# Sorted expert layer: item pipeline two deep, six weight slots, counts earlier, own row buffer for the second group, clearing after the stores

**Trace summary.** One profiled execution on the slowest core, in us unless ns is written; L12 is line 12 of the kernel. 1 busy time (PEld: TensorE's weight loads), 2 busy tenths in 40 slices (PEclk: granted clock), 3 DMA queues, 4 the chain that ended last, 5 costly groups with the idle time before them and its releaser, 6 DMA issues.

```text
span 564.8 us, 8178 instructions
## 1 busy us (share of the span) xinstructions
PE 485.8 (86%) x2852; PEld 342.3 (61%) x2852; DVE 318.5 (56%) x871; ACT 274.9 (49%) x488; POOL 114.2 (20%) x141
## 2 busy tenths in 40 slices
PE   5937867779698999999999997999999998879980
PEld 4837757657444455555589775545565553659970
DVE  5343644446667877775345377877788663402223
ACT  4533433334344656667654644556656556105550
POOL 6153002100408211120010000011111005231551
PEclk9969989988788999999999999999999999999995
DMA  8859104200720000001000000000000001630003
GB/s 313 334 143 280 44 15 166 59 15 15 263 81 1 1 1 1 1 16 61 0 1 1 2 0 1 0 2 0 2 1 0 1 1 43 285 99 10 14 21 116
DMA packets 22567, 33.99 MB, mean 60 GB/s; under 512 B 2349, under 2 KB 18344, under 8 KB 21760
## 3 DMA queue, kind: packets, MB, share of 16 engines
q1 hardware_dynamic: 20192, 28.46, 15.0%
q0 software_dynamic: 2336, 5.02, 2.7%
HBM read 24.91 MB, written 9.85 MB: 62 GB/s over the span
## 4 chain that ended last, share of the span: by engine, by line
issue 67%; PE 19%; DVE 5%; DMA 3%; DVEq 2%; ACT 1%; POOL 1%; SPq 1%; another core or an unknown queue 0%; POOLq 0%; ACTq 0%
PE PS L663 4%; PE PS L785 3%; PE PS L794 3%; PE PS L655 3%; PE PS L646 2%; DVE work L1214 2%; DVEq L1163 2%; PE PS L390 1%; DMA xT_yT<-xT_dram 1%; DVE x_tok L1492 1%; POOL x_pairs L1588 1%; PE PS L703 1%; DVE mx L1315 1%; DVE wc_late L1164 1%; DMA wc_late<-x_pairs 1%
## 5 line engine op out<-in xcount | busy, mean ns | idle before, releaser
L1315 DVE TENSOR_REDUCE mx<-PS 128x1 f32<-128x512 f32 x256 | 164.7, 685 | 46.2 <-PE PS L487 43.6
L925 ACT ACTIVATE wc_late<-PS 128x1024 f32<-128x1024 f32 x128 | 124.0, 1022 | 59.1 <-PE PS L504 58.7
L487 PE MATMUL PS<-Kp,Qs 128*128 128x512 f32 x256 | 99.9, 451 | 10.3 <-DVE mx L1315 8.4
L487 PEld LDWEIGHTS PS<-Kp,Qs 128*128 128x128 f32 x256 | 45.9, 194 | 76.5 <-DVE mx L1315 46.4
L504 PE MATMUL PS<-Qm,Kp 128*128 128x512 f32 x256 | 76.9, 422 | 0.8 <-DVE Qm L1327 0.6
L519 PE MATMUL PS<-wc_late,v_c 128*16 128x512 f32 x512 | 67.6, 600 | 0.7 <-issue 0.7
L504 PEld LDWEIGHTS PS<-Qm,Kp 128*128 128x128 f32 x256 | 47.9, 195 | 18.6 <-ACT wc_late L925 3.8
L1610 POOL CAST Kp<-Ks 32x512 fp32r<-32x512 f32 x40 | 24.4, 610 | 136.0 <-ACT Ks L904 134.1
L1164 DVE COPY wc_late<-wa 128x1028 f32 x28 | 19.5, 697 | 41.4 <-PE PS L663 33.8
L1038 ACT ACTIVATE work<-PS,late 128x160 f32<-128x160 f32 x64 | 20.0, 398 | 34.4 <-PE PS L785 30.3
L1228 DVE SCALAR_TENSOR_TENSOR x_tok<-PS,cw,x_tok 128x128 f32<-128x128 f32 x64 | 18.0, 344 | 31.0 <-PE PS L754 31.0
(11 more groups left out here) (269 smaller groups left out, 724.8 us busy)
## 6 DMA issues: line engine op xcount, KB each, us to landing
wa<-wa_dram SPq DMA_DIRECT2D x8, 514.0 KB, 9.7
wa<-wc_dram SPq DMA_DIRECT2D x2, 2048.0 KB, 14.0
wc_late<-wc_dram SPq DMA_DIRECT2D x2, 2048.0 KB, 10.6
sel<-sel_dram POOLq DMA_DIRECT2D x2, 1024.0 KB, 5.8
wb<-wb_dram SPq DMA_DIRECT2D x1, 2048.0 KB
y_pairs<-work SPq DMA_DIRECT2D x28, 64.0 KB, 1.5
wc_late<-x_pairs SPq DMA_DIRECT2D x6, 256.0 KB, 2.9
late<-late_dram SPq DMA_DIRECT2D x1, 1508.0 KB, 17.0
```

Source lines behind the costliest of these rows:

```text
L487: filled(mm(p, Qs[:, G % 3, qt * P:(qt + 1) * P], Kp[:, G % 3, j, :], start=True, stop=True), (L, "max", G, qt, j))
L925: A(E4[:, 2 * (i % 2) + jp, :, :], p, ACT.Exp, scale=float(HD[L]) ** -0.5).then_inc(taken[f"s{jp}"], 1)
L1315: V.reduce_max(mx[:, G % 2, qt, j:j + 1], p, AX.X).then_inc(taken[filled_at[key][0]], 1)
```

**Timings so far.**

- median of 3 runs: 567.72 us (567.07 to 569.99)
- the profiled execution: 566.74 us
- its span in the trace: 564.8 us
- PE / DVE / ACT / POOL busy: 86% / 56% / 49% / 20%

**Computes.**

```python
def _L0_cond_ref(x, genre_embed, rms_w, wg_W, wg_b, gg_W, gg_b, W1, b1, W2, b2, W3, b3):
    xn = rms_w * (x * jax.lax.rsqrt(mean(x * x) + EPS))
    gate_w = softmax(xn @ wg_W + wg_b + (genre_embed @ gg_W + gg_b))
    topk_w, topk_i = jax.lax.top_k(gate_w, 2)
    cw = jnp.sum(one_hot(topk_i, E) * topk_w[..., None], axis=-2)
    h1 = relu(einsum('bsh,ehm->bsem', x, W1) + b1)       # 128 -> 256
    h2 = relu(einsum('bsem,emn->bsen', h1, W2) + b2)     # 256 -> 256
    out_e = einsum('bsen,enh->bseh', h2, W3) + b3        # 256 -> 128
    return einsum('bseh,bse->bsh', out_e, cw)
# then x + this, attention with 16 heads and a second expert layer (8 experts, top 2),
# a second attention, and a third expert layer (16 experts, 512 wide, top 2)
...
```

**Change tried.** Items get a gap of three numbers between dense and sorted ones (`S0 = EA + 3`). In iteration n TensorE now does `a_h2(n)`, `a_out(n - 2)`, `a_h1(n + 2)`, where it did `a_h1(n + 1)`, `a_out(n - 1)`, `a_h2(n)`. The buffers of the hidden values have three places instead of two, the weight ring six slots instead of four, and the register load of the next expert's number is moved behind the eviction. The counts of the groups stand at items 1 and 3 instead of 3 and 6. The sorted rows of group 1 load into memory of their own (buffers that attention uses later), without a wait for group 0's transposes; the transposed rows are kept for eight tiles. The two DMAs that clear `packed_d` and `pair_d` (1,290 and 1,024 KB), and the load of `wb` (2,048 KB), go behind the stores of both groups.

```diff
@@ -26,9 +26,10 @@
 WA = 4 * MA + 4
 GA = ((1, 4), (4, 8))
 NTA = tuple(2 * (b - a) + EA - 1 for a, b in GA)
-NDA = EA
-NIA = NDA + sum(NTA)
-RING = 4
+S0 = EA + 3
+S1 = S0 + NTA[0]
+NIA = S1 + NTA[1]
+RING, YRING = 6, 4
 NSLOT = EC * CAP
 NST = NSLOT // P
 ROW = D + 1
@@ -128,17 +129,16 @@
         cwT = work[0:EA, 4096:4608]
         OT, aoT, tT = work[:, 3072:3584], work[:, 3584:4096], work[:, 4096:4608]
 
-        h1_a = work[:, 1024:1536].rearrange("p (i c s) -> p i c s", i=2, c=2)
-        h2_a = work[:, 2048:2560].rearrange("p (i c s) -> p i c s", i=2, c=2)
-        y_a = work[:, 1536:2048].rearrange("p (i d) -> p i d", i=RING)
+        h1_a = work[:, 1024:1792].rearrange("p (i c s) -> p i c s", i=3, c=2)
+        y_a = work[:, 1792:2304].rearrange("p (i d) -> p i d", i=YRING)
+        h2_a = work[:, 2304:3072].rearrange("p (i c s) -> p i c s", i=3, c=2)
+        xpT = work[:, 3072:4096].rearrange("p (i s) -> p i s", i=8)
         y_dense = yT.rearrange("p (e d) -> p e d", d=D)
         back_a = [work[:, 0:6 * D].rearrange("p (t k d) -> p t k d", k=2, d=D),
                   yT.rearrange("p (t k d) -> p t k d", k=2, d=D)]
-        a_ring, a_rows, a_cols = (f32_at["wc_late"][:, a:b] for a, b in
-                                  ((0, RING * WA), (RING * WA, RING * WA + 1920), (RING * WA + 1920, RING * WA + 3840)))
-        wa_ring = a_ring.rearrange("p (r n) -> p r n", r=RING)
-        xp_tok = a_rows.rearrange("p (t d) -> p t d", d=D)
-        xpT = a_cols
+        wa_ring = f32_at["wc_late"][:, 0:RING * WA].rearrange("p (r n) -> p r n", r=RING)
+        xp0 = f32_at["wc_late"][:, RING * WA:RING * WA + NTA[0] * D].rearrange("p (t d) -> p t d", d=D)
+
         qH = sb("qH", [P, S], F32R)
         qL = sb("qL", [P, S], F32R)
         kH = sb("kH", [P, S], F32R)
@@ -167,6 +167,12 @@
         wb_high = [spare[:, 6144 + e * MB:6144 + (e + 1) * MB] for e in range(EB)]
         wb_low = [wb_r[:, e * 2 * MB:e * 2 * MB + MB] for e in range(EB)]
         mla_high, mla_low = (spare[:, 4096 + 1024 * i:5120 + 1024 * i] for i in range(2))
+        xp1 = [t.bitcast(F32).rearrange("p (t d) -> p t d", d=D) for t in (kH[:, :], kL[:, :], Qm[:, 0, :], Qm[:, 1, :])]
+
+        def xp_tok(g, q):
+            n = min(4 * q + 4, NTA[g]) - 4 * q
+            return xp0[:, 4 * q:4 * q + n, :] if g == 0 else xp1[q][:, 0:n, :]
+
         rden = sb("rden", [P, TPB, HPG])
         ao = sb("ao", [P, TPB, P])
         x1 = x_tok
...
@@ -318,30 +324,38 @@
             early_jobs[1][at] = [half] + early_jobs[1].get(at, [])
 
 
-        S0, S1 = NDA, NDA + NTA[0]
-        a_jobs = {(3, 2): [("count_a", 0)], (6, 2): [("count_a", 1), ("gates_a",)],
-                  (7, 0): [("xp", 0, 0)], (8, 0): [("xp", 0, 1)], (9, 0): [("xp", 0, 2)], (10, 0): [("xp", 0, 3)],
-                  (9, 2): [("weightsT_a", 0)], (10, 2): [("bias_a", 0)], (11, 2): [("weightsT_a", 1)],
-                  (12, 2): [("bias_a", 1)], (13, 1): [("field", 0)], (14, 1): [("field", 1)],
-                  (14, 0): [("xp", 1, 0)], (18, 0): [("xp", 1, 1)], (20, 0): [("xp", 1, 2)], (22, 0): [("xp", 1, 3)],
-                  **{(13 + k, 2): [("dense_a", 2 * k), ("dense_a", 2 * k + 1)] for k in range(EA // 2)},
-                  (16, 1): [("field", 2)], (18, 1): [("field", 3)],
-                  (29, 1): [("sum_a", 0)], (29, 2): [("cT", 0)], (30, 1): [("qk", 0, 0)], (30, 2): [("v", 0)],
-                  (31, 1): [("stackK", 0), ("stackK2", 0)], (31, 2): [("stackQ", 0)],
-                  **{(32 + k // 2, 1 + k % 2): [half] for k, half in enumerate(halves)}}
-        a_jobs[32, 2] += [("stackK", 1), ("stackK2", 1)]
-        a_jobs[33, 2] += [("stackQ", 1)]
-        a_jobs[35, 2] += [("place", 0)]
-        a_jobs[36, 2] = [("stackK", 2), ("stackK2", 2), ("maxT", 0), ("max", TPB, 0), ("max", TPB, 1)]
+        a_jobs = {(1, 0): [("count_a", 0)], (3, 2): [("count_a", 1)], (5, 2): [("gates_a",)],
+                  (S0 - 2, 1): [("xp", 0, 0)], (S0 + 1, 1): [("xp", 0, 1)], (S0 + 5, 1): [("xp", 0, 2)],
+                  (S0 + 9, 1): [("xp", 0, 3)], (S1 - 3, 0): [("xp", 1, 0)], (S1 + 1, 1): [("xp", 1, 1)],
+                  (S1 + 5, 1): [("xp", 1, 2)], (S1 + 9, 1): [("xp", 1, 3)],
+                  (12, 2): [("weightsT_a", 0)], (13, 2): [("bias_a", 0)], (14, 2): [("weightsT_a", 1)],
+                  (15, 2): [("bias_a", 1)], (14, 0): [("field", 0)], (16, 0): [("field", 1)],
+                  (18, 0): [("field", 2)], (20, 0): [("field", 3)],
+                  **{(16 + k, 2): [("dense_a", 2 * k), ("dense_a", 2 * k + 1)] for k in range(EA // 2)},
+                  (31, 1): [("sum_a", 0)], (31, 2): [("cT", 0)], (32, 0): [("qk", 0, 0)], (32, 2): [("v", 0)],
+                  (33, 0): [("stackK", 0), ("stackK2", 0)], (33, 2): [("stackQ", 0)],
+                  **{(34 + k // 2, 2 * (k % 2)): [half] for k, half in enumerate(halves)}}
+        a_jobs[34, 2] += [("stackK", 1), ("stackK2", 1)]
+        a_jobs[35, 2] += [("stackQ", 1)]
+        a_jobs[37, 2] += [("place", 0)]
+        a_jobs[38, 2] = [("stackK", 2), ("stackK2", 2), ("maxT", 0)]
+        a_jobs[39, 2] = [("max", TPB, 0), ("max", TPB, 1)]
         A_ONLY = ("count_a", "gates_a", "xp", "weightsT_a", "bias_a", "field", "dense_a", "sum_a")
 
+        def live(n):
+
+            return 0 <= n < EA or S0 <= n < NIA
+
         def item_a(n):
-            if n < NDA:
+            if n < EA:
                 return None, n
             return (0, n - S0) if n < S1 else (1, n - S1)
 
+        def xp_at(g, i):
+            return 4 * ((TPB * g + i // 4) % 2) + i % 4
+
         def weights_of(n):
-            return wa[:, n, :] if n < NDA else wa_ring[:, (n - S0) % RING, :]
+            return wa[:, n, :] if n < EA else wa_ring[:, (n - S0) % RING, :]
 
 
         late_jobs = {0: [("turn", NGB - 1)], 1: [("aoT", B - 1)], 2: [("proj", B - 1)], 3: [("logits", B - 1)],
...
@@ -640,7 +654,7 @@
                 else:
                     pe.wait_ge(ring_set, n - S0 + 1)
                     wait_taken(pe, ("xp", g, i // 4))
-                    x = xpT[:, i * P:(i + 1) * P]
+                    x = xpT[:, xp_at(g, i), :]
                 p, w = claim(("a1", n), ("p2", "p3")[n % 2]), weights_of(n)
                 for c in range(2):
                     last = mm(p[:, c * P:(c + 1) * P], w[:, c * P:(c + 1) * P], x, start=True, stop=True)
@@ -652,7 +666,7 @@
                 for c in range(2):
                     for k in range(2):
                         o = MA + k * MA + c * P
-                        last = mm(p[:, c * P:(c + 1) * P], w[:, o:o + P], h1_a[:, n % 2, k, :], start=(k == 0), stop=(k == 1))
+                        last = mm(p[:, c * P:(c + 1) * P], w[:, o:o + P], h1_a[:, n % 3, k, :], start=(k == 0), stop=(k == 1))
                 filled(last, ("a2", n))
 
             def a_out(n):
@@ -660,7 +674,7 @@
                 p, w = claim(("a3", n), "m0"), weights_of(n)
                 for k in range(2):
                     o = 3 * MA + k * P
-                    last = mm(p[:, 0:P], h2_a[:, n % 2, k, :], w[:, o:o + P], start=(k == 0), stop=(k == 1))
+                    last = mm(p[:, 0:P], h2_a[:, n % 3, k, :], w[:, o:o + P], start=(k == 0), stop=(k == 1))
                 filled(last, ("a3", n))
 
             def count_a(g):
@@ -674,8 +688,8 @@
                 filled(last, ("acount", g))
 
             def xp(g, q):
-                pe.wait_ge(xp_in[q], 16 * (g + 1))
-                transposes(("xp", g, q), "mi", [xp_tok[:, t, :] for t in range(4 * q, min(4 * q + 4, NTA[g]))])
+                pe.wait_ge(xp_in[g][q], 16)
+                transposes(("xp", g, q), "mi", [xp_tok(g, q)[:, t, :] for t in range(min(4 * q + 4, NTA[g]) - 4 * q)])
 
             def weightsT(kind, b):
 
@@ -713,17 +727,18 @@
                     first["job"](name, *at, *([("m1", "pv")] if name == "max" else []))
 
             a_h1(0)
-            for n in range(NIA + 1):
+            a_h1(1)
+            for n in range(NIA + 2):
                 for k in a_jobs.get((n, 0), []):
                     a_job(*k)
-                if n + 1 < NIA:
-                    a_h1(n + 1)
-                if n:
-                    a_out(n - 1)
+                if live(n):
+                    a_h2(n)
+                if live(n - 2):
+                    a_out(n - 2)
                 for k in a_jobs.get((n, 1), []):
                     a_job(*k)
-                if n < NIA:
-                    a_h2(n)
+                if live(n + 2):
+                    a_h1(n + 2)
                 for k in a_jobs.get((n, 2), []):
                     a_job(*k)
 
...
+                    last = A(h2_a[:, n % 3, c, :], p[:, c * P:(c + 1) * P], ACT.Relu, bias=w[:, o:o + 1])
                 last.then_inc(taken[filled_at["a2", n][0]], 1)
 
             def a_out(n):
                 p = wait_full(act, ("a3", n))[:, 0:P]
-                if n < NDA:
+                if n < EA:
                     A(y_dense[:, n, :], p, ACT.Copy).then_inc(taken["m0"], 1)
                 else:
```

(98 more changed lines are left out.)

**Forecast.** The prediction took TensorE to bound the kernel, itself bound in the sorted layer by waits for evictions. It summed 10.5 + 4.5 + 1.5 - 2, about 14.5 us, from 567.7 to 553 us, with 545 to 561 us as the range.

**After the run.** The edit saved 1.9% of the run time.

| | before | changed |
|---|---|---|
| median | 567.79 us (565.49 to 572.33, 10 runs) | 557.74 us (553.09 to 559.94, 10 runs) |
| ratio to before | | 0.9805, 95% interval 0.9767 to 0.9842 |
| profiled execution, its span | 566.74 us, 564.8 us | 559.46 us, 557.3 us |

The change saves 10.0 us by the medians; 553 us was predicted. The ratio is taken over all executions and not from the medians, and of 568 us it gives 11.1 us. The profiled execution of the changed kernel lies 1.7 us above its median and has the lowest granted clock of twelve (0.939; the others 0.942 to 0.957).

The account below looks back on a forecast made before the run.

Parts of the forecast that it names:

- the relay: Sorted layer: with one item of lead, TensorE's third product waits for VectorE's eviction of the second; 10.5 us expected back.
- the early count: Kernel start: first group's count comes some 6 us earlier, scatter and load follow; 4 to 5 us gain, 4.5 in sum.
- a transpose of weights: Sorted layer: a 2.9 us TensorE wait, counted in the 14.4 us of which 10 to 11 us were expected back.
- the 8.0 us wait for sorted rows: Kernel start: TensorE's wait in which everything behind the first group's count, scatter and load, was said to end.
- The clock term: Early stretch: perhaps 1 to 2 us from a clock above 0.67 and from the clearing that leaves it; 1.5 in sum.
- The term for late transfers: Second group's gather: clearing, next layer's load and last weights meet it, VectorE stands some us; 2 us taken off.

**Why the prediction was right, and where its terms were off.**

The prediction said 553 us (545 to 561), as a sum of 10.5 us from the relay between TensorE and its evictions, 4.5 us from the earlier count, 1.5 us from clock and traffic, less 2 us for transfers that now meet the second group's gather. Measured were 557.74 us against 567.79 us before: the direction and the main mechanism held, the gain is 10.0 instead of 14.5 us (11.1 us by the ratio of all executions). Two terms of the sum failed, the early count and the clock.

**The main cause is the second item of lead.** With the item order of one lead put back and all else of the change kept, the kernel took 566.25 us beside 568.05 us for the kernel before; that alone is 8.6 of the 11.1 us by the ratios (0.9956 against 0.9805), give or take some 3 us by an estimate from the two intervals. The relay was rightly read: TensorE's waits for VectorE's eviction, 10.4 us before, are gone, and an item in mid-layer takes 1.79 us instead of 2.74 us (2.31 us with one item of lead). The term, 10.5 us, can't be told from 8.6 us by these intervals. In the traces the second item of lead wins 10.0 us between the last dense product and attention's first exponent scores (98.5 against 108.5 us), and the dense items end 2.1 us later with it. The prediction also counted 2.9 us for a transpose of weights among the relay's waits. VectorE's copy of those weights, at 50.7 us, ended that wait, and VectorE had just stood 3.1 us for a late signal, of the kind described below; so this was no wait of the relay.

Behind attention's first transpose the changed kernel gives something back. The last nine items (seven before) now run beside attention's first jobs, and the way from that transpose to the first exponent scores takes 39.0 us (33.8 us before). The granted clock goes with a good part of this: 11.7 of the 39.0 us lay at the lower clock, from 103.3 to 110.1 us in one piece, and with the same nine items the way took 35.4 us in two other kernels, where 1.9 and 2.2 us of it did (clearing and load back at their old places; first group's sum freed of its wait). It took 41.2 us where 17.4 us did (second count later). These are single executions. With the first group's sum freed of its wait for the gather the kernel was only 1.6 us faster by the ratios (0.9777 against 0.9805), within the noise, so the total does not hang on this one wait.

**The step that failed is the early count (4.5 us).** The count came 6.8 us earlier and so did the scatter, but the first sorted result did not: its third product stands at 55.0 us where it stood at 46.6 us. With the counts put back the kernel took 556.84 us, the same as with them early (557.74 us), so the term is zero, to about 3 us. The prediction took from the 8.0 us wait for sorted rows that the start hangs on the rows. In the changed kernel it hangs on the dense items, whose third products must all be done before the first sorted rows' transposes, and they are held up while GpSimd scatters: from 20.8 to 39.3 us the signals of TensorE's products come up to 7 us late. Normally they come 0.01 to 0.02 us after the product's modelled end. The kernel before shows the same, at 28.4 to 34.3 us and 45.9 to 49.0 us, but there six of the eight dense third products were done by 28.5 us, in the changed kernel three by 22.5 us. Moved up, the two scatters make one stretch, 18.7 to 37.6 us, across the dense items.

That the indirect scatters do this is shown: with direct DMAs of the same bytes in their place the late signals are gone in the first 45 us, dense items end at 30.7 us instead of 44.2, the first sorted third product comes at 42.3 us instead of 55.0, and the kernel took 543.92 us beside 564.16 us for the kernel before (ratio 0.9632 against 0.9805, 9.8 us of 564). The first group's rows were not sooner with them: their load is issued at 29.3 us, and at 28.2 us in the changed kernel. Whether the early count would bring its 4.5 us beside such a quiet scatter was not tested; that the first sorted third product then comes 4.3 us before that of the old kernel is no proof of it, since the old kernel has its own late signals and another order of items. How the scatter holds up TensorE's signals, and whether the products themselves or only their signals are late, no record here tells.

The Trainium skill, page "TensorE: Matmul & The Clock Gate", section "The cost: per-tile semaphore tail", says that completion signals of the tiles of a packed matmul go one after another, at about 26 ns each. No run here packs tiles, so that price is not tested; the single signals of this kernel come 0.01 to 0.02 us behind the modelled end outside the scatters, and 2 to 7 us behind it during them, far more than such a price.

**The clock term (1.5 us) went the other way.** A gain was expected from a clock above 0.67 in the stretch from 28 to 42 us. It was 0.51 there and 0.64 in the next 14 us, about 24 us at the lower level (28.2 to 52.1 us) against about 10 before. The clock fell while TensorE stood idle, in a wait of 3.75 us behind late signals; with direct DMAs, where those signals were not late, it was at the lower level for 6.8 us only (31.9 to 38.7 us).

**The term for late transfers (minus 2 us)** is not borne out by the traces. From attention's first exponent scores on, the kernel takes 414.5 us with the late transfers, 414.2 us in the kernel before and 415.0 us with clearing and load put back to their old places, and VectorE's sum of the second group comes 8.4 us earlier than in the kernel before (161.6 against 170.0 us) where the scores come 7.9 us earlier. With clearing and load put back the kernel took 554.00 us, but the intervals of the two kernels overlap (0.9718 to 0.9807 and 0.9767 to 0.9842), and what its profiled execution wins it has won before the late transfers would start. Whether there is a gain, and from what, stays open.

What the rest of the change brings (six slots, three buffers, earlier register load, own row buffer) is small in time: without the second item of lead the kernel is 0.4% (2.5 us) faster than before (ratio 0.9956, 0.9927 to 0.9986). In mid-layer it takes 0.43 us off an item, but the first sorted third product then comes at 48.8 us, 2.2 us later than before, and eight items instead of seven fall among attention's first jobs.

**What to carry to other kernels.**

A wait that shows in every item of a relay can be counted and taken away with one more item of lead; count then how many items really run in that stretch, and which stretches have another pace or another clock. Before moving a producer earlier, look at what its own traffic does to the engines that work meanwhile, and at what else the consumer must finish first; both ate the early start here. When a consumer waits for a "remote" signal although the engine named by the program was done long before, look at what other engines did in that stretch, and replace that work by something of the same size to see whether it is the cause.

**What the runs showed of the hardware.**

While GpSimd issues indirect DMAs of 128 rows (0.97 us each), signals of TensorE's products can come 2 to 7 us late. It doesn't happen at each of them: the eight gathers from 146.8 to 156.9 us in the kernel before show none, the same eight gathers in the changed kernel, now beside the clearing and the load of `wb`, show six late signals, 1.1 to 2.8 us behind, that arrive from 154.4 to 157.4 us. Direct DMAs from the same queue showed none in the first 45 us.

The first group's six gathers took 1.27 us each in the changed kernel, where VectorE copies weights every 1.8 us beside them; the second group's eight, without copies beside them, took 1.00 us. In the kernel before, with a copy every 2.74 us, the six took 1.07 us each. The Trainium skill, page "SBUF — State Buffer", section "SBUF: two separate sides", says that GpSimd can't write descriptors while such a fp32 copy of VectorE holds the port that they share; the trace agrees in direction.
